# A state-space loop: four C-row buffers for three, one GpSimd product in the softplus polynomial, two results written in place

**Profile.** How to read it: one execution, slowest core, us unless ns; L and a number is a source line. 1 busy time by engine, 2 the same in 40 slices (tenths; PEclk the granted TensorE clock), 3 DMA queues, 4 the chain that set the end, 5 groups by cost and what they waited for, 6 DMA issues and landing times.

```text
span 906.4 us, 12531 instructions
## 1 busy us (share of the span) xinstructions
PE 815.6 (90%) x5092; PEld 501.0 (55%) x5092; DVE 550.1 (61%) x668; ACT 432.6 (48%) x649; POOL 303.6 (33%) x148
## 2 busy tenths in 40 slices
PE   8698797987899899999999999998999799989977
PEld 3243332342345456656666776676676565656745
DVE  4899899899995333233532452438783445474586
ACT  4774755645524555555645212224664222233475
POOL 0199999899870000000001010111019991000000
PEclk9899999899999999999999999999999999999999
DMA  9677766667992100000001031406000000000001
GB/s 311 188 199 185 207 166 168 180 184 178 239 264 106 84 1 1 2 0 1 1 1 53 1 106 59 180 19 256 3 3 1 1 1 1 1 1 1 1 4 44
DMA packets 26520, 77.02 MB, mean 85 GB/s; under 512 B 3584, under 2 KB 10496, under 8 KB 25344
## 3 DMA queue, kind: packets, MB, share of 16 engines
q1 hardware_dynamic: 25696, 74.13, 28.5%
q0 software_dynamic: 768, 2.10, 0.7%
HBM read 68.75 MB, written 7.08 MB: 84 GB/s over the span
## 4 chain that ended last, share of the span: by engine, by line
PE 58%; DVE 13%; ACT 9%; DMA 8%; POOL 7%; issue 5%; POOLq 0%; SPq 0%; DVEq 0%; ACTq 0%
PE ps L1324 11%; PE ps L1240 10%; DMA region_b<-m_rows 5%; POOL region_c L476 4%; PE ps L1421 4%; PE ps L1447 4%; PE ps L1287 4%; PE ps L1312 3%; PE ps L1063 3%; PE ps L1126 3%; DVE region_c L1905 3%; DMA region_c<-m_rows 2%; PE ps L1245 2%; POOL region_b L476 2%; DVE ps L1900 2%
## 5 line engine op out<-in xcount | busy, mean ns | idle before, releaser
L1240 PE MATMUL ps<-xnT,region_a 128*128 128x512 f32 x256 | 121.2, 603 | 3.0 <-ACT region_c L725 2.3
L476 POOL TENSOR_TENSOR region_c<-region_c,region_b 128x1024 f32<-128x1024 f32 x42 | 100.9, 2410 | 50.2 <-DVE region_c L1905 46.9
L1126 PE MATMUL ps<-region_c,ident 128*128 128x512 f32 x168 | 86.1, 639 | 20.2 <-POOL region_c L476 13.4
L1905 DVE TENSOR_TENSOR_SCAN region_c<-region_c,ps 128x1024 f32<-128x1024 f32 x43 | 97.9, 2284 | 2.6 <-ACT ps L660 1.3
L497 POOL DMA_INDIRECT f_in<-xn,f_row x8 | 8.0, 998 | 268.1 <-DVE f_row L2016 266.3
L1324 PE MATMUL ps<-region_a,region_c 128*128 128x256 f32 x384 | 90.3, 381 | 0.0
L1324 PEld LDWEIGHTS ps<-region_a,region_c 128*128 128x128 f32 x384 | 72.3, 190 | 24.5 <-issue 16.3
L1240 PEld LDWEIGHTS ps<-xnT,region_a 128*128 128x128 f32 x256 | 47.6, 192 | 46.2 <-issue 36.4
L1982 DVE COPY region_b<-ps 128x512 f32<-128x512 f32 x32 | 21.5, 690 | 80.2 <-PE ps L1298 73.9
L1900 DVE TENSOR_TENSOR ps<-ps,region_c 128x1024 f32<-128x1024 f32 x52 | 63.2, 1215 | 8.7 <-PE ps L1099 8.7
L1126 PEld LDWEIGHTS ps<-region_c,ident 128*128 128x128 f32 x168 | 32.2, 199 | 57.4 <-issue 32.6
(11 more groups left out here) (256 smaller groups left out, 1590.3 us busy)
## 6 DMA issues: line engine op xcount, KB each, us to landing
region_b<-m_rows SPq DMA_DIRECT2D x43, 512.0 KB, 4.8
region_c<-m_rows SPq DMA_DIRECT2D x21, 512.0 KB, 4.8
xn<-m_brows SPq DMA_DIRECT2D x12, 512.0 KB, 5.5
region_a<-in_x_wo SPq DMA_DIRECT2D x2, 2048.0 KB, 10.8
m_rows<-region_b SPq DMA_DIRECT2D x4, 512.0 KB, 5.9
region_a<-in_x_wq SPq DMA_DIRECT2D x8, 256.0 KB, 7.6
region_b<-in_f_fc SPq DMA_DIRECT2D x1, 2048.0 KB, 7.9
region_b<-in_f_proj SPq DMA_DIRECT2D x1, 2048.0 KB, 12.3
```

The lines of the kernel that those rows point to most:

```text
L476: pool.tensor_tensor(m_hc[u % 3], m_h[u % 3], m_cb[u % 3], ALU.mult).then_inc(sem("m_hc"), 1)
L1126: last = pe.matmul(ps[:, 4 + c, :], ident[:, :], m_hc[u % 3][:, c * HALF:c * HALF + HALF], start=(n == 0), stop=(n == DST - 1))
L1240: last = pe.matmul(b, w, xnT[:, k, cols(it)], start=(k == 0), stop=(k == KH - 1))
L1905: dve.tensor_tensor_scan(m_h[u % 3], m_da[u % 3].rearrange("p b t -> p (b t)"), inputs(u), 0.0, ALU.mult, ALU.add).then_inc(sem("m_scan"), 1)
```

**Starting point.**

- median of three runs: 903.22 us (902.37, 903.22, 908.53)
- span of the profiled execution: 906.4 us
- TensorE busy in the span: 815.6 us (90%)
- VectorE busy: 550.1 us (61%)
- ScalarE busy: 432.6 us (48%)
- GpSimd busy: 303.6 us (33%)
- mean of a VectorE product by delta * x (128x1024): 1215 ns
- mean of a scan (128x1024): 2282 to 2284 ns
- load of 512 KB of C rows, issue to landing (median): 4.8 us

**Task.**

```python
dt_full = dtl @ W_dt.T + b_dt
delta = softplus(dt_full + b_dt)
x = silu(conv1d(x, conv_w) + conv_b)             # causal, 4 taps, by channel
# over time, for every channel d and state n:
#   h[d,n] = exp(delta[d] * A[d,n]) * h[d,n] + delta[d] * x[d] * B[n]
#   y[d]   = sum_n h[d,n] * C[n]
y = (y + x * D_param) * silu(z)
return y @ W_out.T
```

**Change tried.** A fourth buffer of C rows is put at B 40, over the place of `m_part` and `m_sq`; its first load waits until the parts have been copied out, and each load waits for the C product of four steps before. The polynomial e - e²/2 + e³/3 is computed as e * ((e/√3 - 0.75/√3)² + 0.8125): two ScalarE activations, the second of which waits for the first, and one GpSimd product at step 8, in place of two activations and a product and a sum on GpSimd at steps 7 and 9. Relu goes straight into the buffer of delta, and the convolution with its bias straight into the buffer of x.

```diff
-        m_cb = [view("B", 32, [TOK]), view("B", 36, [TOK]), view("C", 12, [TOK])]
+        m_cb = [view("B", 32, [TOK]), view("B", 36, [TOK]), view("C", 12, [TOK]), view("B", 40, [TOK])]
...
-        m_rest, m_dtl, m_e, m_ln, m_pos, m_acc = [view("A", 4 * i, [TOK]) for i in range(6)]
-        m_below, m_sq, m_poly = m_rest, view("B", 40, [TOK]), view("B", 44, [TOK])
+        m_rest, m_dtl, m_e, m_ln = [view("A", 4 * i, [TOK]) for i in range(4)]
+        m_below, m_poly = m_rest, view("B", 44, [TOK])
...
-                if u >= 3:
-                    sp.wait_ge(sem("m_hc"), u - 2)
-                load(m_cb[u % 3], m_rows[k][8 * n:8 * n + 8].partition_broadcast(DST), f"ld_cb{u % 3}")
+                if u == C_ROWS - 1:
+                    sp.wait_ge(sem("ld_sb"), 96)
+                if u >= C_ROWS:
+                    sp.wait_ge(sem("m_hc"), u - C_ROWS + 1)
+                load(m_cb[u % C_ROWS], m_rows[k][8 * n:8 * n + 8].partition_broadcast(DST), f"ld_cb{u % C_ROWS}")
...
-            def softplus_product(k):
-                pool.wait_ge(sem("m_sq"), k)
-                pool.tensor_tensor(m_poly, m_poly, m_sq, ALU.mult).then_inc(sem("m_pa"), 1)
-
             def softplus_poly(k):
-                pool.wait_ge(sem("m_pa"), k)
-                pool.tensor_tensor(m_poly, m_poly, m_e, ALU.add).then_inc(sem("m_pb"), 1)
+                pool.wait_ge(sem("m_rest"), k)
+                pool.tensor_tensor(m_poly, m_poly, m_e, ALU.mult).then_inc(sem("m_pb"), 1)
 
             def softplus_sum(k):
                 pool.wait_ge(sem("m_sel"), k)
-                if k >= 2:
-                    pool.wait_ge(sem("m_da"), DST * (k - 1))
-                pool.tensor_tensor(m_delta[k % 2].rearrange("p b t -> p (b t)"), m_pos, m_ln, ALU.add)\
-                    .then_inc(sem("m_delta"), 1)
+                delta = m_delta[k % 2].rearrange("p b t -> p (b t)")
+                pool.tensor_tensor(delta, delta, m_ln, ALU.add).then_inc(sem("m_delta"), 1)
...
                 if k < NK - 1:
-                    if n == 7:
-                        softplus_product(k + 1)
-                    if n == 9:
+                    if n == 8:
                         softplus_poly(k + 1)
...
-                act.activation(m_pos, src, ACT.Relu, bias=mpar[:, k, 7:8])
+                if k >= 2:
+                    act.wait_ge(sem("m_du"), k - 1)
+                act.activation(m_delta[k % 2].rearrange("p b t -> p (b t)"), src, ACT.Relu, bias=mpar[:, k, 7:8])
...
             def step_poly(k):
-                act.activation(m_poly, m_e, ACT.Identity, scale=1.0 / 3.0, bias=half_col)
-                act.activation(m_sq, m_e, ACT.Square).then_inc(sem("m_sq"), 1)
+                after(act.activation(m_poly, m_e, ACT.Square, scale=3.0 ** -0.5, bias=root_col))
+                act.activation(m_poly, m_poly, ACT.Identity, bias=rest_col).then_inc(sem("m_rest"), 1)
...
             def convolved(k):
-                act.activation(m_acc, done("conv", k), ACT.Identity, bias=mpar[:, k, 4:5]).then_inc(sem("m_conv"), 1)
+                act.activation(m_u[:, k, :], done("conv", k), ACT.Identity, bias=mpar[:, k, 4:5])\
+                    .then_inc(sem("m_conv"), 1)
```

More of the change, by code:

```diff
@@ L42 @@
 SHARED = (4, 9, 14)
+C_ROWS = 4
 SORTED = 5
@@ L130, in program @@
         one_col = small[:, 1:2]
-        half_col, thr_col = small[:, 6:7], small[:, 7:8]
+        root_col, thr_col, rest_col = small[:, 6:7], small[:, 7:8], small[:, 2:3]
         gq_col, gk_col, g_col = small[:, 3:4], small[:, 4:5], small[:, 5:6]
@@ L472, in _ @@
                 pool.wait_ge(sem("m_scan"), u + 1)
-                pool.wait_ge(sem(f"ld_cb{u % 3}"), 16 * (u // 3 + 1))
+                pool.wait_ge(sem(f"ld_cb{u % C_ROWS}"), 16 * (u // C_ROWS + 1))
                 if u >= 3:
                     pool.wait_ge(sem("m_y"), u - 2)
-                pool.tensor_tensor(m_hc[u % 3], m_h[u % 3], m_cb[u % 3], ALU.mult).then_inc(sem("m_hc"), 1)
+                pool.tensor_tensor(m_hc[u % 3], m_h[u % 3], m_cb[u % C_ROWS], ALU.mult).then_inc(sem("m_hc"), 1)
                 if u + 3 < NK * DST and shared(u + 3):
@@ L628, in convolved @@
             def convolved(k):
-                act.activation(m_acc, done("conv", k), ACT.Identity, bias=mpar[:, k, 4:5]).then_inc(sem("m_conv"), 1)
+                act.activation(m_u[:, k, :], done("conv", k), ACT.Identity, bias=mpar[:, k, 4:5])\
+                    .then_inc(sem("m_conv"), 1)
             def channels(k):
                 act.wait_ge(sem("m_conv"), k)
-                act.activation(m_u[:, k, :], m_acc, ACT.Silu).then_inc(sem("m_u"), 1)
+                act.activation(m_u[:, k, :], m_u[:, k, :], ACT.Silu).then_inc(sem("m_u"), 1)
             act.wait_ge(sem("m_proj"), 1)
@@ L1824, in _ @@
             dve.memset(eps_col, EPS)
-            dve.memset(head_rows, 0.0).then_inc(sem("head_rows"), 1)
-            dve.wait_ge(sem("head_rows"), 1)
+            after(dve.memset(head_rows, 0.0))
             for a in range(4):
@@ L1830, in _ @@
             dve.memset(unmagic_col, -MAGIC)
-            dve.memset(half_col, -0.5)
+            dve.memset(root_col, -0.75 * 3.0 ** -0.5)
+            dve.memset(rest_col, 0.8125)
             dve.memset(thr_col, LOG1P_SPLIT)
@@ L1869, in first_step @@
                 after(dve.copy_predicated(m_ln, m_below.bitcast(mybir.dt.uint32), poly))
-                dve.tensor_tensor(m_delta[0].rearrange("p b t -> p (b t)"), m_pos, m_ln, ALU.add)\
-                    .then_inc(sem("m_delta"), 1)
+                delta = m_delta[0].rearrange("p b t -> p (b t)")
+                dve.tensor_tensor(delta, delta, m_ln, ALU.add).then_inc(sem("m_delta"), 1)
             def select_log(k):
@@ L1913, in _ @@
             dve.wait_ge(sem("m_scan"), u + 1)
-            dve.wait_ge(sem(f"ld_cb{u % 3}"), 16 * (u // 3 + 1))
+            dve.wait_ge(sem(f"ld_cb{u % C_ROWS}"), 16 * (u // C_ROWS + 1))
             dve.wait_ge(sem("m_y"), u - 2)
             for c in range(2):
-                dve.tensor_tensor(m_hc[u % 3][:, cs[c]], m_h[u % 3][:, cs[c]], m_cb[u % 3][:, cs[c]], ALU.mult)\
+                dve.tensor_tensor(m_hc[u % 3][:, cs[c]], m_h[u % 3][:, cs[c]], m_cb[u % C_ROWS][:, cs[c]], ALU.mult)\
                     .then_inc(sem("m_hc_last"), 1)
```

**After the run.** The kernel now needs 0.51% less time.

The changed kernel took 899.78 us (median of 12 runs, 897.31 to 902.34), the kernel before 904.47 us in the same series (12 runs, 901.54 to 910.19). The ratio is 0.9949, with a 95% interval from 0.9928 to 0.9971: faster by 4.7 us, inside the range given, with a gain of about three quarters of the forecast 6.5 us.

A forecast was written before the change was run, and what follows sets the result against it. The prediction took GpSimd to pace the state-space loop, with VectorE's idle time capping the gain, and TensorE to fill the rest. 5.5 us plus 1 to 2 us from the fourth buffer made about 6.5: 896.7 us, between 890.5 and 902.

The forecast's parts named there:

- GpSimd sets the pace: State-space loop, 40 to 270 us: GpSimd is the fuller engine; removing 2.35 us in each of three blocks gains 5.5 us.
- the bound from idle time: First three loop stretches: VectorE can shorten each only by its idle 2.3, 5.1 and 4.6 us; counted 1.5 + 2 + 2.
- The fourth buffer: Last block of the loop: C-row loads start one product earlier, and VectorE can give back 1 to 2 us.
- GpSimd's two waits of 1.9 us: Last block of the loop: two GpSimd waits that look like C-row loads, which the fourth buffer would start earlier.
- Slower by later B rows: Loop: earlier C loads delay B-row loads, shared GpSimd products start a microsecond later twelve times, about 909 us; over 1% slower 0.04.

**Why the prediction was right.**

**The main cause.** The loop has four blocks of 16 steps, and a block is a race of two engines that are almost equally full, GpSimd and VectorE, where each waits for the other's results. The change takes one GpSimd product of 2.35 us out of each of three blocks, ahead of VectorE's predicated copy, which puts the polynomial in for the logarithm. That shortens both: GpSimd by the product itself, and VectorE because the copy no longer waits for the polynomial and no longer begins just behind the start of another GpSimd product. The copy fell from 3.4 to about 1.5 us, and the step that holds it by 2.0 to 2.3 us in each of the three blocks, 6.6 us in all. At the end of the loop 4.9 us of that are left, and the medians differ by 4.7 us (904.47 to 899.78 us).

**Neither alone brings the whole gain**; that is what the runs showed. In the kernel before, with GpSimd held back until the copy was done, which cost it 1.7 us of idling a block, the copies took 1.3 us and the time did not fall (ratio 1.0012). In the changed kernel, with a product of 1.89 us given back to GpSimd behind the copy, the copies stayed short and the gain was gone (1.0023). In the kernel before, with 2.1 us of GpSimd's work a block taken out behind the copy and the copy left at 3.4 us, there was no gain (1.0023), and only 0.6 us of it reached the next block. The changed kernel, with the polynomial finished two steps later, was slower than the kernel before (1.0096), though GpSimd did as little work as in the whole change. In the kernel before, with the polynomial moved two steps sooner and no work removed, a part of the gain did come (0.9959), with copies of 2.6, 1.8 and 2.4 us. So a shorter copy alone is worth something, and the two shares are not split. The change also finishes the polynomial one step sooner than before, and the one product was not run at the old step 9. The first five steps of the second block took 20.6 us where TensorE's granted clock averaged 0.57 of full speed and 19.3 us where it averaged 0.79; what the clock adds there was not isolated.

**GpSimd sets the pace.** The prediction put the gain on GpSimd's removed product and bounded it by VectorE's idle time, 5.5 us for three blocks. The source and the rough size were right, the reason was half of it. VectorE's idle time hardly shrank: over the same two blocks, from step 12 of the first block to step 12 of the third, VectorE waited 7.2 us for TensorE before its products in the kernel before and 7.2 us in the kernel after, and only 0.5 us of waiting for the polynomial went. What shrank was its busy time, by 5.5 us in the three copies. That this is the same number as the bound from idle time is chance. The step that failed is reading VectorE's busy time as work: three copies of 10.1 us, against about 1.35 us each with GpSimd idle, held some 6 us of standing still, which the profile counts as busy.

The Trainium skill has a rule for it. Its page "SBUF — State Buffer", in the section "Who interferes with whom", says that a VectorE instruction with two inputs in SBUF contends with a GpSimd instruction that reads SBUF, and in the section "SBUF: two separate sides" that whichever starts first keeps the shared ports for its whole duration. The traces agree: the copy, whose mask and data both lie in SBUF, took 3.40 us when it began 0.2 us after the start of a GpSimd product, 1.31 to 1.36 us with GpSimd idle, and the GpSimd product that began beside it 3.48 in place of 2.36 us. VectorE's scans, with one of their two inputs in PSUM, took 2.28 us in all of these kernels.

**The fourth buffer.** The prediction gave it 1 to 2 us in the last block. That term was mis-sized: it is nothing that shows. The new polynomial with three buffers took 900.1 us (ratio 0.9935), no more than the whole change, and from step 12 of the third block to the loop's last scan it is 64.3 us before and 64.9 us after. GpSimd's two waits of 1.9 us, which looked like late loads to the prediction, were gone also with three buffers: of the four other profiles with three buffers, three show no wait of GpSimd for a load and one shows one of 1.0 us. They were those of one execution, and little hung on them: behind one of them VectorE waited 0.9 us for an input that GpSimd's delayed product makes, behind the other not at all.

**The chain of waits**, the chain of work that ended last, is no price for the buffer, and the prediction did not use it. It gives DMA 8% of the span before and nothing after; first before, then after:

```profile
PE 58%; DVE 13%; ACT 9%; DMA 8%; POOL 7%; issue 5%; POOLq 0%; SPq 0%; DVEq 0%; ACTq 0%
PE 67%; DVE 14%; ACT 10%; issue 6%; POOL 2%; DMA 0%; DVEq 0%; POOLq 0%; ACTq 0%
```

8% of 906 us are over 70 us, and the kernel became 4.7 us shorter. In the loop the chain names a load of C rows twelve times as what came last, nearly always before a GpSimd product; GpSimd stood idle for them for under 4 us.

**Slower by later B rows.** The prediction's way to a slower time, C loads that delay the loads of B rows, did not come: those landed in 5.3 us (5.5 before), and GpSimd's waits in the loop name no load.

**What to carry to other kernels.**

Where two engines run neck and neck through a loop, a microsecond taken from one may be worth little until the other gets one too; look for the one edit that shortens both, and test it by giving the work back at a place where it touches only one. An instruction that takes two and a half times as long in one place as elsewhere may be waiting inside its busy time: compare the durations of one group, and look at what the other engine began just before. And producing a value two steps sooner may bring a part of what making it cheaper brings: 0.2 to 0.6% here, where the cheaper polynomial, which was also a step sooner, brought 0.4 to 0.9%.

**What the runs showed of the hardware.**

A predicated copy of 128x1024 float32 on VectorE costs 1.31 to 1.36 us with GpSimd idle and up to 3.42 us when it begins just behind the start of a GpSimd product of 2.36 us: in all 18 copies that began during a GpSimd product, from 0.2 us behind its start to 0.4 us ahead of its end, the copy ended 1.2 us after that product, and the GpSimd product that began beside the copy ended 2.2 us after the copy. That second product took 0.9 to 1.1 us longer than 2.36 us. So one collision costs VectorE up to 2.1 us and GpSimd up to 1.1 us; the change moved it to a moment at which VectorE loses at most 0.3 us, and GpSimd still loses 1.0 to 1.1. A GpSimd product of a 128x1024 tile with itself took 1.89 us, one of two different tiles 2.35 us.
